# The first tile's low-half matmuls moved between the first and the second block product

## What was changed

In `one_pair` of TensorE's program the loop over the two tiles' low halves becomes a function `low_half`. It is called for the first tile right behind the first block product, and for the second tile where the loop stood, behind the fourth. Each call takes its own waits along. The other engines' programs are as they were.

```diff
--- before.py
+++ after.py
@@ -660,10 +660,21 @@
             pe.wait_ge(t3_ready, 2)
             pe.wait_ge(t4_ready, 2)
 
+            def low_half(p, t, seven):
+                pe.wait_ge(xl_ready, 2 * p + t + 1)
+                pe.wait_ge(a_ready, 2 * p + t + 1)
+                if t == 1:
+                    pe.wait_ge(ah_by_t4, seven)
+                pe.wait_ge((left_kept, second_ready)[t], p)
+                for k in range(KT):
+                    mm = low_by_left(t, wh if t == 0 else t4, H1_AT if t == 0 else Q, k)
+                mm.then_inc(xl_used[t], 1)
+
             def one_pair(p, b, i, one_more, two_more):
                 seven = p - PLAIN + 1
                 pe.wait_ge(xh_ready, 2 * p + 1)
                 product(prod[0][:, :], xh[:, b, 0], wl1).then_inc(p1_done, 1)
+                low_half(p, 0, seven)
                 pe.wait_ge(s2_ready, seven)
                 product(prod[1][:, :], s2, t2).then_inc(p6_done, 1)
                 pe.wait_ge(s3_ready, seven)
@@ -671,15 +682,7 @@
                 product(prod[0][:, :], s3, t3).then_inc(p7_done, 1)
                 pe.wait_ge(u2_ready, seven)
                 product(prod[1][:, :], s1, t1).then_inc(p5_done, 1)
-                for t in range(2):
-                    pe.wait_ge(xl_ready, 2 * p + t + 1)
-                    pe.wait_ge(a_ready, 2 * p + t + 1)
-                    if t == 1:
-                        pe.wait_ge(ah_by_t4, seven)
-                    pe.wait_ge((left_kept, second_ready)[t], p)
-                    for k in range(KT):
-                        mm = low_by_left(t, wh if t == 0 else t4, H1_AT if t == 0 else Q, k)
-                    mm.then_inc(xl_used[t], 1)
+                low_half(p, 1, seven)
                 pe.wait_ge(first_ready, p)
                 for t in range(2):
                     for k in range(KT):
```

## The program it belongs to

```python
def _L0_cond_ref(x, adapter_ids, base_weight, base_bias, lora_A_w, lora_B_w):
    result = jnp.einsum('bsd,od->bso', x, base_weight) + base_bias
    A = lora_A_w[adapter_ids]
    Bw = lora_B_w[adapter_ids]
    h = jnp.einsum('bsd,brd->bsr', x, A)
    lora_out = jnp.einsum('bsr,bor->bso', h, Bw)
    result = result + lora_out
    return result.astype(x.dtype)

x = x + _L0_cond_ref(x, itok_B_6_15, base_weight, base_bias, lora_A_w, lora_B_w)
```

## Where the time went without the edit

| quantity | value |
| --- | --- |
| time, median of 3 runs | 809.61 us (807.72 to 810.72) |
| time of the profiled execution | 808.4 us |
| its span | 806.7 us |
| PE (TensorE matmul) busy | 739.9 us, 92% |
| DVE (VectorE) busy | 585.0 us, 73% |
| ACT (ScalarE) busy | 165.1 us, 20% |
| POOL (GpSimd) busy | 168.0 us, 21% |
| granted TensorE clock, mean of the span | 0.977 |

### Its profile

The page is one execution under the profiler, slowest core; times in us unless marked ns, Lnnn a source line. Parts: engine busy times, 40 slices in busy tenths (PEclk is TensorE's granted clock), DMA queues, the critical chain, the costliest instruction groups (busy, mean ns, idle before and its releaser), DMA issues. The chain is left out here.

```text
span 806.7 us, 14538 instructions
## 1 busy us (share of the span) xinstructions
PE 739.9 (92%) x4192; PEld 649.1 (80%) x4192; DVE 585.0 (73%) x1151; ACT 165.1 (20%) x343; POOL 168.0 (21%) x114
## 2 busy tenths in 40 slices
PE   1769788999999999999999999999999999999997
PEld 1768677888888888888888888888888888888886
DVE  4966857777778777777887777778777777787752
ACT  2414122211212222112122211212222112122200
POOL 4602012212122221211222212122221121222210
PEclk9888798999999999999999999999999999999999
DMA  9635355556666555566665556666555566665541
GB/s 202 139 112 168 72 160 165 161 144 183 187 192 176 158 158 153 152 189 189 189 162 161 157 143 173 188 189 190 151 160 156 142 185 189 189 170 160 160 132 56
DMA packets 123347, 130.28 MB, mean 162 GB/s; under 512 B 12738, under 2 KB 106947, under 8 KB 123332
## 3 DMA queue, kind: packets, MB, share of 16 engines
q1 hardware_dynamic: 122756, 129.57, 57.8%
q10 hardware_dynamic: 576, 0.52, 0.3%
HBM read 79.70 MB, written 50.33 MB: 161 GB/s over the span
## 5 line engine op out<-in xcount | busy, mean ns | idle before, releaser
L569 PE MATMUL right<-wh,xh 128*128 128x512 f32 (+1 forms) x528 | 210.2, 398 | 23.1 <-DVE t L804 16.5
L569 PE MATMUL prod<-t,s 128*128 128x512 f32 x720 | 178.5, 398 | 22.2 <-ACT res L551 22.2
L569 PEld LDWEIGHTS prod<-t,s 128*128 128x128 f32 x720 | 135.1, 191 | 61.0 <-issue 33.6
L442 POOL TENSOR_TENSOR s<-xl,s 128x1024 fp32r<-128x1024 f32 x30 | 72.2, 2406 | 413.8 <-PE right L569 411.3
L569 PE MATMUL main<-wh,xh 128*128 128x288 f32 x512 | 151.4, 297 | 0.0
L569 PE MATMUL edge<-wh,xh 128*128 128x288 f32 x512 | 150.2, 295 | 0.0
L569 PEld LDWEIGHTS right<-wh,xh 128*128 128x128 f32 x528 | 101.6, 192 | 24.4 <-DVE t L804 16.5
L569 PEld LDWEIGHTS edge<-wh,xh 128*128 128x128 f32 x512 | 96.9, 189 | 21.3
L433 POOL TENSOR_TENSOR s<-xh 128x1024 fp32r<-128x1024 f32 x30 | 73.2, 2438 | 186.7 <-PE prod L569 150.2
L461 ACT CAST xh<-x_turned 128x1024 fp32r<-128x1024 f32 x64 | 67.4, 1054 | 148.4 <-DVE x_turned L708 148.2
L569 PEld LDWEIGHTS main<-wh,xh 128*128 128x128 f32 x512 | 97.1, 190 | 0.0
(11 more groups left out here) (82 smaller groups left out, 1055.3 us busy)
## 6 DMA issues: line engine op xcount, KB each, us to landing
x_raw<-in_x SPq DMA_DIRECT2D x256, 128.0 KB, 3.4
out<-res SPq DMA_DIRECT2D x64, 512.0 KB, 2.9
b_moving<-b_bounce SPq DMA_DIRECT2D x192, 128.0 KB, 3.3
b_bounce<-b_split SPq DMA_DIRECT2D x64, 256.0 KB, 2.5
a_raw<-in_L_cond_lora_A_w SPq DMA_DIRECT2D x128, 64.0 KB
b_raw<-in_L_cond_lora_B_w SPq DMA_DIRECT2D x128, 64.0 KB, 1.8
w_raw<-in_L_cond_base_weight SPq DMA_DIRECT2D x12, 256.0 KB, 10.8
w_raw<-in_L_cond_base_weight ACTq DMA_DIRECT2D x4, 128.0 KB, 5.2
```

Source lines behind the costliest of these rows:

```text
L442: nc.gpsimd.tensor_tensor(s4[:, :, :], xl[:, 0].bitcast(F32), s2[:, :, :].bitcast(F32), ALU.subtract).then_inc(s4_ready, 1)
L569: return nc.tensor.matmul(bank, stationary, moving, start=first, stop=last, skip_group_check=True)
```

## Expected

TensorE was taken to bound the loop over pairs of tiles. Removing its wait gains 20.5 us in the steady pairs and about 1 us at the first and last: 809.6 - 21.5 = 788.1 us, predicted 788, between 785 and 795.

## Measured

Faster: a run takes 2.2% less time than it did.

The kernel took 791.36 us (median of 4 runs, 790.9 to 791.82) against 809.7 us before: ratio 0.9776, 95% interval 0.9756 to 0.9796, 18.3 us faster. The granted TensorE clock stayed at 1.00 in the steady pairs (130 to 760 us) of both.

The account below looks back on a forecast made before the run.

Parts of the forecast that it names:

- the gain of the removed wait: TensorE's steady pairs: the third product no longer waits for ScalarE's copy of the first, 28 x 0.73 = 20.5 us gained.
- The margin: Before TensorE's third product: its wait of 0.74 us for ScalarE's copy becomes about 1.2 us to spare.
- no new wait, or a short one: VectorE's run behind the fourth product, which ends 1.23 us later in the pair: expected to add no term to the sum.
- about 1 us to spare: VectorE before the transposed h: it splits h 0.63 us later, and of 1.65 us idle about 1 us is left.
- the prediction's way to the other side: VectorE's later run makes the transposes of h late, say 1.0 us a pair: 8 us more, 817 us; slower 0.04.
- About 1 us of gain: First and last pair: about 1 us more gained there, on top of the 20.5 us of the steady pairs.
- the accumulators are free by the pair's start: TensorE's moved low half: the accumulators it needs, of the pair before, are emptied before the pair begins; no size given.

## Review

### Why the prediction was right, and where it was not

The forecast was 788 us, between 785 and 795, and the kernel took 791.4 us. The direction and its cause were right. That the total came this close is luck: the gain of the removed wait was put 7.5 us too low, and the 10 us that a second limit took back were put at nothing.

**The cause, shown.** Before, TensorE's third block product had to wait in every pair for ScalarE to copy the first product out of the bank that it writes: 28 recorded waits of 0.73 us in the steady pairs. With 1.97 us of other matmuls put ahead of the second product, the copy is done in time and this wait is gone from the trace. The margin is the 1.2 us that the prediction gave it: the copy still begins 3.82 us after the first product and ends at 405.86 us, and the third product's turn comes at 407.07 us. With the matmuls where they were and only that copy moved up in ScalarE's program, the kernel took 790.9 us, the same as with the change (791.4 us). The equal totals alone would not show that the order is worth nothing, because the limit described below holds both kernels. But in its first steady rounds, which that limit did not yet hold up, the kernel with only the copy moved took 22.22 us a pair, just what the changed order takes where nothing is left to wait for. So the gain is the removed wait, not the order of the matmuls as such.

**The size of a wait was put too low.** The prediction took a wait to cost what the trace records as idle, 0.73 us, 20.5 us in all. When nothing was left to wait for, in the changed kernel with the loads of A and B issued earlier, a pair took 22.22 us, against 23.22 us before: a full 1.0 us for each. The rest can be found in the rows. A matmul of 512 columns has a record of 0.39 us, but in a stream one begins every 0.227 us (24 of them from 405.25 to 410.69 us after the change); where the stream breaks, the overlap of 0.16 us is lost. And the 16 matmuls behind the wait took 3.75 us (412.71 to 416.46 us before), where 16 x 0.227 = 3.63 us would have done: 0.12 us to get going again. 0.74 + 0.16 + 0.12 = 1.02 us. The ends of matmul records are modelled, but the starts give the same: in an unbroken stream the third product would have begun 8 x 0.227 us after the second, at 411.81 us, and it began at 412.71 us, 0.90 us later; 0.12 us more make 1.02 us. The Trainium skill, "TensorE: Matmul & The Clock Gate", section "Step-by-step: what each phase is for", says that the drain of one matmul is hidden by the fill of the next only in a stream; the trace agrees, with 0.227 us between starts against 0.39 us for one record. So the removed wait was worth about 28 x 1.0 = 28 us, not 20.5.

**The new wait was put at nothing, and cost 10 us.** The prediction expected "no new wait, or a short one", and its sum had no term for one. A short one came: TensorE waits for the split h, 0.3 us at most in the matmuls' rows. After the change a steady pair takes 22.57 us, 0.35 us more than TensorE needs: 28 x 0.35 = 10 us. What sets it is a cycle that TensorE is no part of. In the changed kernel VectorE ends the first tile's low part of B at about 395.9 us; the DMA queue's program has waited for this to write it out, and only behind that write, in program order, does it issue the loads of A and of B for the pair after. The chain of waits of the stretch shows the last issue and the load that follows:

```profile
408.09 0.05 issue
...
408.28 1.77 DMA b_raw<-in_L_cond_lora_B_w
```

and the queue's own timeline the way there:

```profile
395.94 0.83 SPq L264 DMA_DIRECT2D b_bounce<-b_split  x2
398.66 5.07 SPq L244 DMA_DIRECT2D a_raw<-in_L_cond_lora_A_w  x4
405.58 3.04 SPq L254 DMA_DIRECT2D b_raw<-in_L_cond_lora_B_w  x4
...
418.50 0.82 SPq L264 DMA_DIRECT2D b_bounce<-b_split  x2
```

The reader can follow the round: write of B at 395.94, the last load of B issued by 408.28 and landed 1.77 us later, VectorE's transpose of it at 410.07 after 1.54 us of idling, then additions, sums and low parts without a gap, and the next write of B at 418.50: 22.56 us, the period of the pairs. More than half of the round, from 395.94 to about 408.1 us, is the queue's own program, which issues two writes and eight loads one after the other and reads the adapter numbers for the loads; the last load itself takes 1.77 us. VectorE splits h only behind all this, at 418.67 us, so TensorE's transpose of h comes late. With the loads issued ahead of that write the cycle is cut: VectorE's wait for B is gone, no wait is left on TensorE in the steady pairs, and the kernel took 781.4 us, 26.3 us less than the kernel before in the same measurement (807.7 us). Whether a shorter issuing program would cut the cycle as well was not tried. The Trainium skill, "DMA: Bandwidth & Descriptors", section "Anatomy of one DMA — SWDGE (gpsimd) path", says that DMA engines don't wait on semaphores; the sequencer that issues does, before it dispatches. The section is on DMAs that GpSimd issues, and these are issued by SyncE; their trace agrees in so far as the loads stood behind the wait in the issuing program: the first load of A was issued at 398.66 us, 2.7 us after the write of B (395.94 us) that waited for VectorE.

**VectorE's lateness was looked for in the wrong place.** The prediction saw that VectorE's run to the split h hangs on the fourth product, which ends later, and found about 1 us to spare. That sum was right: with the B loads out of the way VectorE idled 1.10 us for the transposed h. With both tiles' halves moved, 2 us more, this term did become the limit: TensorE waited 1.1 us in every pair and the kernel took 818.3 us against 807.7 us before, slower. That was the prediction's way to the other side (817 us). It did not happen with one half. What the prediction missed was a second chain into VectorE's run: the trace before had 0.27 us of idling before the second transpose of B in the pair that was read, 5.4 us in 19 waits over the steady part.

```profile
DVE b_turned L758 <- DMA b_raw<-in_L_cond_lora_B_w: 5.4, 19, 0.9
...
414.21 0.68 DVE L758 STREAM_TRANSPOSE b_turned<-b_raw 128x256 f32<-128x256 f32 x1 [0.27 <-DMA b_raw<-in_L_cond_lora_B_w]
```

That wait cost nothing then, but it pointed to a chain with little slack: 23.22 us a pair less the 22.56 us of the cycle is 0.66 us, and removing the wait for the copy shortened TensorE's round by 1.0 us.

**The first pair.** About 1 us of gain was expected from the first pair that `one_pair` works and from the last. There was none: TensorE's wait of 1.8 us for the copy in the first pair is gone, but the moved low half waited 1.9 us itself until ScalarE had emptied the accumulator of the pair before, and the transpose of h waited 5.0 us for VectorE instead of 3.7 (before: 103.02 and 122.65 us, after: 101.11 and 123.81 us).

```profile
103.02 5.50 PE L569 MATMUL prod<-t,s 128*128 128x512 f32 x16 [1.78 <-ACT res L551]
...
122.65 0.45 PE L573 MATMUL prod<-ident,h_split 128*96 128x128 f32 x1 [3.67 <-DVE h_split L779]
...
101.11 0.37 PE L569 MATMUL main<-wh,xl 128*128 128x288 f32 x1 [1.88 <-ACT res L491]
...
123.81 0.45 PE L573 MATMUL prod<-ident,h_split 128*96 128x128 f32 x1 [4.98 <-DVE h_split L782]
```

That the accumulators are free by the pair's start is true of the steady pairs only.

**The sum.** Steady pairs: 28 us of wait removed, 10 us given back, 18.0 us. The first pair lost 0.4 us (34.94 to 35.32 us); since it took 34.70 us in the changed kernel with the loads issued earlier, a loss this small can't be told from scatter. In the profiled executions another 1.1 us was lost ahead of the loop, where the programs are the same, so that the spans differ by 16.6 us. This start lay anywhere from 94.53 to 95.66 us in the five profiles, so it is not the change's. The medians differ by 18.3 us with the first measurement of the kernel before (809.7 us) and by 16.4 us with the second (807.74 us).

### What to carry to other kernels

Price a wait of the busiest engine by the step from one round to the next and not by the idle time alone: a break in a stream of matmuls cost 1.0 us where 0.73 us was recorded. Before you forecast what a shorter round brings, walk every cycle that runs through the other engines and the DMA queue from round to round, and take the longest as the floor; here short idle times on an engine that wasn't the bottleneck, ended by a load, marked a cycle nearly as long as the round (22.56 of 23.22 us). In this DMA queue's program an issue stood behind every wait ahead of it, so try loads for later rounds ahead of a wait for this round's results (10 us here).

### What was not expected of the hardware

The weight loads' rows told the cost of a wait on TensorE better than the matmuls' rows did. Before, weight loads idled 31.5 us in the 28 steady waits, where the matmuls' rows had 20.5 us and the true cost (the steps less 22.23 us, 28 times) was about 28 us. After the change they idled 10.3 us for the split h, where the matmuls' rows had 2.8 us and the true cost was 10 us. With only the copy moved it was 12.2 us against 5.8 us, at a true cost of 11.4 us, and with both halves moved 37.4 us against 30.8 us, at 37.0 us. Why the two kinds of rows differ was not tested. The row of the first case, from the kernel before:

```profile
PEld prod L569 <- issue: 31.5, 28, 1.1
```
